# A walk over pairs of edge tiles in attention, and an edge stage written out with one radial addition moved

**Profiler page.** How to read it: one execution, slowest core, us unless ns; L and a number is a source line. 1 busy time by engine, 2 the same in 40 slices (tenths; PEclk the granted TensorE clock), 3 DMA queues, 4 the chain that set the end, 5 groups by cost and what they waited for, 6 DMA issues and landing times. The chain is left out here.

```text
span 1987.4 us, 36805 instructions
## 1 busy us (share of the span) xinstructions
PE 1608.9 (81%) x8653; PEld 1301.4 (65%) x8654; DVE 1563.5 (79%) x3831; ACT 1080.1 (54%) x3858; POOL 1195.4 (60%) x1236
## 2 busy tenths in 40 slices
PE   1759998999998999677957777777777774779996
PEld 0448877877787788654546565556556653679986
DVE  4849998999999899785459999999999998632221
ACT  0349888888888898242155444444444421434443
POOL 0068878877787887000067777777777742067764
PEclk9759999999999999888989999999999996599998
DMA  3255555555555555002266666666666663358884
GB/s 96 96 164 157 163 152 147 165 152 152 156 163 147 151 161 138 7 25 98 94 184 193 186 176 177 179 178 177 177 179 175 172 171 107 131 151 207 212 202 104
DMA packets 123082, 299.07 MB, mean 150 GB/s; under 512 B 19927, under 2 KB 46966, under 8 KB 122742
## 3 DMA queue, kind: packets, MB, share of 16 engines
q0 software_dynamic: 76672, 229.81, 42.9%
q1 hardware_dynamic: 45078, 66.86, 10.4%
q10 hardware_dynamic: 1120, 0.23, 0.1%
HBM read 267.57 MB, written 30.20 MB: 150 GB/s over the span
## 5 line engine op out<-in xcount | busy, mean ns | idle before, releaser
L1299 POOL DMA_INDIRECT att_G<-vq,k_src_s x424 | 463.5, 1093 | 252.0 <-issue 114.0
L682 POOL DMA_INDIRECT edges_G<-tab,k_src_i x400 | 399.0, 998 | 199.3 <-issue 96.3
L1467 PE MATMUL att_ps_a<-att_G,k_X 128*128 128x264 f32 x848 | 221.0, 405 | 78.4 <-DVE att_G L1374 78.4
L813 PE MATMUL edges_ps_a<-edges_ring,edges_hot 128*128 x848 | 257.4, 385 | 2.2 <-DVE edges_hot L626 2.2
L1467 PEld LDWEIGHTS att_ps_a<-att_G,k_X 128*128 128x128 f32 x848 | 156.5, 194 | 121.9 <-DVE att_G L1374 96.3
L1428 PE MATMUL att_ps_k<-l_K,att_hotT 128*128 x848 | 210.6, 392 | 28.4 <-ACT att_hotT L1503 19.2
L814 PE MATMUL edges_ps_a<-edges_ring,edges_hot 128*128 x848 | 207.2, 326 | 0.0
L1503 ACT ACTIVATE att_hotT<-att_ps_t 128x512 f32<-128x512 f32 x106 | 63.3, 597 | 263.7 <-PE att_ps_t L1420 263.7
L1428 PEld LDWEIGHTS att_ps_k<-l_K,att_hotT 128*128 128x128 f32 x848 | 155.6, 193 | 58.3 <-issue 40.5
L759 DVE TENSOR_TENSOR l_acc<-l_acc,edges_ps_a 128x256 f32 x424 | 174.7, 412 | 23.6 <-PE edges_ps_a L814 21.3
L1383 DVE TENSOR_TENSOR l_acc<-l_acc,att_ps_a 128x264 f32 x424 | 177.7, 419 | 19.7 <-DVE l_acc L1383 13.1
(11 more groups left out here) (374 smaller groups left out, 3569.4 us busy)
## 6 DMA issues: line engine op xcount, KB each, us to landing
l_acc<-in_W SPq DMA_DIRECT2D x56, 512.0 KB, 4.5
att_G<-vq,k_src_s POOLq DMA_INDIRECT x424, 3.7
tab<-nodes_row SPq DMA_DIRECT2D x25, 256.0 KB, 2.2
edges_G<-tab,k_src_i POOLq DMA_INDIRECT x400, 3.7
vq<-qkv_row SPq DMA_DIRECT2D x25, 256.0 KB, 2.0
l_W<-in_W SPq DMA_DIRECT2D x1, 4096.0 KB, 16.8
k_X<-in_x SPq DMA_DIRECT2D x1, 3200.0 KB, 14.3
xs<-k_X SPq DMA_DIRECT2D x1, 3200.0 KB, 10.9
```

Source lines behind the costliest of these rows:

```text
L682: e.indirect_dma_start(out=G[:, b, j, :], out_offset=None, in_=d["tab0"], in_offset=bass.IndirectOffsetOnAxis(ap=cols(k["src_i"], g * GT + ...
L813: e.matmul(ps_a[j][:, 0:D], hot[:, b % 2, j, :], cols(flat, slot, D), start=True, stop=False)
L1299: e.indirect_dma_start(out=G[:, (g % NB) * GT + j, :], out_offset=None, in_=d["vq"], in_offset=bass.IndirectOffsetOnAxis(ap=k["src_s"][:, ...
L1467: e.matmul(ps_a[s % 4][:, 0:A], hot[:, g % 12, j, :], G[:, (g % NB) * GT + j, 0:A], start=True, stop=True).then_inc(sum_ps, 1)
```

**Timings so far.**

- median of 3 runs: 1990.56 us (1986.41 to 1993.02)
- profiled execution, its own time: 1989.09 us
- its span in the profile: 1987.4 us
- busy over the span: TensorE 81%, VectorE 79%, GpSimd 60%, ScalarE 54%

**Task.**

```python
# layer 0, on edges: x0 the 64 scalars, x1 the 64 vectors of a node, sh1 the edge's direction
dot = jnp.einsum('eum,em->eu', x1, sh1) / SQ3
out0 = (x0 @ w00 + dot @ w11) * INV_TP
out1 = (jnp.einsum('eu,uv->ev', x0, w01)[:, :, None] * sh1[:, None, :] + jnp.einsum('eum,uv->evm', x1, w10)) * INV_TP
...
act = jax.nn.softmax(full, axis=-1)
msgs = act * tp2_flat
agg = jax.ops.segment_sum(msgs, dst, num_segments=atom_feature.shape[0])
return atom_feature + agg
# layer 1, attention over the edges of each node
scores = jnp.einsum('ehd,ehd->eh', q[src], k[dst]) / jnp.sqrt(jnp.asarray(DIM_OUT, dtype=x.dtype))
m = jax.ops.segment_max(scores, dst, num_segments=n)
e = jnp.exp(scores - m[dst])
z = jax.ops.segment_sum(e, dst, num_segments=n)
p = e / jnp.maximum(z[dst], 1e-16)
out = jax.ops.segment_sum(v[src] * p[:, :, None], dst, num_segments=n)
```

**Patch.** The edge stage's three loops become straight code. The first of the two radial additions moves from GpSimd to VectorE, and VectorE's order in a group is changed: the sums of a block are added two in this group and two in the next. ScalarE has two of its steps swapped. Attention gets a walk of its own in which the two steps of a pair of edge tiles always meet the same node tile: 448 steps in 112 blocks. TensorE sums the pair in PSUM, and VectorE adds two sums a block instead of four. The new walk is found between the layers, in the block that also adds the layer's sums to the nodes; setup no longer finds the source indices and keys of the old walk, and keeps the two transposed tables for it.

```diff
                 def direct(g):
 
-                    e.wait_ge(xm_ok, g + 1)
-                    wait(e, xr_ok, g)
-                    e.tensor_tensor(xs[:, :, :], xm[:, g % 2, :, 0, :], xm[:, g % 2, :, 1, :], ALU.add).then_inc(xs_ok, 1)
                     e.wait_ge(xs_ok, g + 1)
                     e.tensor_tensor(G[:, g % GB, :, 64:128], xs[:, :, :], xm[:, g % 2, :, 2, :], ALU.add).then_inc(xr_ok, 1)
...
+                def halved(g, b):
+
+                    e.wait_ge(xm_ok, g + 1)
+                    wait(e, xr_ok, g)
+                    e.tensor_tensor(xs[:, :, :], xm[:, b % 2, :, 0, :], xm[:, b % 2, :, 1, :], ALU.add).then_inc(xs_ok, 1)
+
...
-                def body(it, last=False):
+                def body(it, to, last=False):
                     for b in range(UN):
                         g = it * UN + b
-                        fixed = isinstance(g, int)
-                        first = fixed and g < 2
-                        more = not (last and b + 2 >= UN)
-                        if more:
+                        if not (last and b + 2 >= UN):
                             turn(g + 2, (b + 2) % UN, it + 1 if b + 2 >= UN else it)
-                        to = [] if first else walk_values(nc, e, k, "walk_n", g - 2)
-
-                        def single(j):
-                            if not first:
-                                add(g - 2, j, to[j])
-                        single(0)
+                        older, to = to, (walk_values(nc, e, k, "walk_n", g - 2) if g > 1 else None)
+                        if older:
+                            add(g - 3, 2, older[2])
+                        if not (last and b + 2 >= UN):
+                            halved(g + 2, b)
+                        scalar_sum(g, b)
+                        if older:
+                            add(g - 3, 3, older[3])
                         divisor(g)
-                        single(1)
                         weights(g, b)
-                        scalar_sum(g, b)
                         turned(g, b)
+                        if to:
+                            add(g - 2, 0, to[0])
                         if not (last and b == UN - 1):
                             largest(g + 1)
-                        single(2)
-                        if not (fixed and g == 0):
+                        if g > 0:
                             hots(g - 1, b - 1)
+                        if to:
+                            add(g - 2, 1, to[1])
                         scalar_part(g)
-                        single(3)
-                turn(0, 0, 0)
-                turn(1, 1, 0)
+                    return to
+                for g in range(2):
+                    turn(g, g, 0)
+                    halved(g, g)
                 largest(0)
-                body(0)
-                with e.Fori(1, NI - 1) as it:
-                    body(it)
-                body(NI - 1, last=True)
+                to = None
+                for it in range(NI):
+                    to = body(it, to, last=it == NI - 1)
                 hots(NG - 1, NG - 1)
+                for j in (2, 3):
+                    add(NG - 3, j, to[j])
                 for blk in range(NG - 2, SB):
...
-                body(0)
-                with e.Fori(1, NI - 1) as it:
-                    body(it)
-                body(NI - 1, last=True)
+                for it in range(NI):
+                    body(it, last=it == NI - 1)
                 for blk in range(NG - 2, SB):
...
                         exps(g)
+                        if not end:
+                            hidden(g + 1, (b + 1) % UN)
                         if not (isinstance(g, int) and g == 0):
                             crossed(g - 1, (b - 1) % UN)
-                        if not end:
-                            hidden(g + 1, (b + 1) % UN)
                         weighted(g)
...
-NQ = -(-STEPS // SS)
+STEPS1 = ET + 2 * (NT - 1)
+SB1 = -(-STEPS1 // GT)
+NQ = -(-STEPS1 // SS)
 NB = 10
...
                 def added(g, to, j):
                     if g >= 0:
                         wait(e, scaled, 2 * (g // 4))
-                        s = g * GT + j
+                        s = g * 2 + j
                         e.wait_ge(sum_ps, s + 1)
                         e.wait_ge(acc_ok, s + 1)
-                        a = place(acc, to[j], A)
+                        a = place(acc, to[2 * j], A)
...
                     to = walk_values(nc, e, k, "walk_n", c) if c >= 0 else None
-                    if g < SB:
+                    if g < SB1:
                         scored(g)
                     added(c, to, 0)
                     if chain and i < 2:
                         (local, carried)[i](q)
-                        added(c, to, 1)
-                    if g < SB:
+                    if g < SB1:
                         summed(g)
-                    if chain and i < 2:
-                        added(c, to, 2)
-                        if i == 1:
-                            shifted(q)
-                    else:
-                        added(c, to, 1)
-                    if 0 <= b < SB:
+                    if chain and i == 1:
+                        shifted(q)
+                    if 0 <= b < SB1:
                         message(b)
-                    if not (chain and i < 2):
-                        added(c, to, 2)
-                    added(c, to, 3)
+                    added(c, to, 1)
                     if chain and i == 2:
                         rescaled(q)
-                e.wait_ge(acc_ok, SB * GT + 1)
+                e.wait_ge(acc_ok, SB1 * 2 + 1)
...
                 def aggregated(g):
-                    for j in range(GT):
-                        s = g * GT + j
-                        if j == 0:
-                            e.wait_ge(msg_ok, g + 1)
+                    e.wait_ge(msg_ok, g + 1)
+                    for j in range(2):
+                        s = g * 2 + j
                         wait(e, acc_ok, s - 2)
-                        e.matmul(ps_a[s % 4][:, 0:A], hot[:, g % 12, j, :], G[:, (g % NB) * GT + j, 0:A],
-                                 start=True, stop=True).then_inc(sum_ps, 1)
+                        for i in range(2):
+                            x = e.matmul(ps_a[s % 4][:, 0:A], hot[:, g % 12, 2 * j + i, :], G[:, (g % NB) * GT + 2 * j + i, 0:A],
+                                         start=i == 0, stop=i == 1)
+                        x.then_inc(sum_ps, 1)
...
-def add_acc0(nc, k):
+def between_layers(nc, k):
+
     with ExitStack() as ctx:
-        s = Mem(nc, ctx, "add0").sem("s")
-        block = ctx.enter_context(nc.Block())
-
-        @block.vector
-        def _(e):
-            X, acc = k["X"], k["acc0"]
-            e.tensor_tensor(X[:, :, 0:64], X[:, :, 0:64], acc[:, :, 0:64], ALU.add)
-            for m in range(3):
-                e.tensor_tensor(X[:, :, 64 + m:256:3], X[:, :, 64 + m:256:3], acc[:, :, 64 + 64 * m:128 + 64 * m], ALU.add)
-            e.engine_nop().then_inc(s, 1)
+        m = Mem(nc, ctx, "pairs")
+        step_i, half_i = m.sb("step_i", [P, 4], I32), m.sb("half_i", [P, 4], I32)
+        step, half, odd, tcol, edge = (m.sb(n, [P, 4]) for n in ("step", "half", "odd", "tcol", "edge"))
+        hit = m.sb("hit", [P, ET // 2])
+        tbc, nbase = m.sb("tbc", [P, 4, P]), m.sb("nbase", [P, 512])
+        pick, dst1 = m.sb("pick", [P, 4, SW]), m.sb("dst1", [P, 512])
+        ps_e, ps_k, ps_z = (m.ps(n, [P, 512]) for n in ("ps_e", "ps_k", "ps_z"))
+        numbered, own, spread, edge_ps, picked, found_ps = (m.sem(n) for n in ("numbered", "own", "spread", "edge_ps", "picked", "found_ps"))
+        with nc.Block() as block:
+            @block.gpsimd
+            def _(e):
+                e.iota(step_i[:, :], pattern=[[P, 4]], base=0, channel_multiplier=1).then_inc(numbered, 1)
+
+            @block.vector
+            def _(e):
+                n = [0]
+
+                def link(ins):
+                    ins.then_inc(own, 1)
+                    n[0] += 1
+                    e.wait_ge(own, n[0])
+
+                e.wait_ge(numbered, 1)
+                e.tensor_copy(step[:, :], step_i[:, :])
+                link(e.tensor_single_scalar(half_i[:, :], step_i[:, :], 1, ALU.arith_shift_right))
+                link(e.tensor_copy(half[:, :], half_i[:, :]))
+                link(e.scalar_tensor_tensor(odd[:, :], half[:, :], -2.0, step[:, :], ALU.mult, ALU.add))
+                for c in range(4):
+                    link(e.tensor_scalar(hit[:, :], k["ends2"][:, :], half[:, c:c + 1], 0.0, ALU.is_le, ALU.add,
+                                         accum_out=tcol[:, c:c + 1]))
+                link(e.scalar_tensor_tensor(edge[:, :], tcol[:, :], 2.0, odd[:, :], ALU.mult, ALU.add))
+                e.tensor_copy(tbc[:, :, :], edge[:, :].unsqueeze(2).to_broadcast([P, 4, P])).then_inc(spread, 1)
+                X, acc = k["X"], k["acc0"]
+                e.tensor_tensor(X[:, :, 0:64], X[:, :, 0:64], acc[:, :, 0:64], ALU.add)
```

(67 more changed lines are left out.)

**Outcome.** Change in run time: -3.2%.

The changed kernel takes 1925.58 us (median of 4 runs, 1919.31 to 1928.83) against 1988.91 us for the one before (4 runs): a ratio of 0.9675, 95% interval 0.9648 to 0.9702. It is 63 us faster; 45 us were forecast. The profiled execution took 1927.62 us, its span is 1925.9 us.

A forecast was written before the change was run, and what follows sets the result against it. It took GpSimd, with TensorE close behind, to pace the edge stage, and VectorE, then GpSimd after the change, to bound attention. Sum: 39 + 16 - 10 = 45 us less, about 1945 us, between 1905 and 1978.

The forecast's parts named there:

- GpSimd's addition was worth 10 us in the forecast: Edge stage: taking 0.74 us from GpSimd shortens a group by about 0.1 us until TensorE binds, 10 us in 100 groups.
- The loops were worth 29 us: Edge stage: VectorE waits 3.2 us on issue at each of nine loop turns; straight code saves 29 us.
- The new order was worth nothing in the forecast: Edge stage: the prediction gave no term to the changed order of VectorE's sums and ScalarE's steps.
- The forecast of the edge stage (39 us): Edge stage: 10 us from the moved addition and 29 us from the loops, 39 us less.
- VectorE would take the addition: Edge stage: VectorE fits the 0.41 us addition, since its tiny operations seem stretched while GpSimd works.
- The strongest way to a slower time: VectorE's operations stay stretched, edge group 6.9 us, attention gains nothing, new chain costs 15 us: about 2000 us; slower 0.07.
- GpSimd would bind attention: Attention: with fewer VectorE additions GpSimd binds; 448 gathers end where 424 did, some 617 us after the start.
- the shorter lead and drain: Attention: what is saved is the lead of two or three blocks and a shorter drain, about 16 us.
- The chain between the layers at 10 us: Between the layers: some 25 more VectorE operations and two TensorE lookups in series, set against setup's loss, 10 us more.

**Why the forecast was right in its direction and short in its size.**

**Main cause.** Most of the 63 us comes from one addition of 0.74 us a group in the edge stage that was moved from GpSimd to VectorE: that alone, in the kernel before, took 44 us off the whole (ratio 0.9781, 0.9764 to 0.9797), and putting it back on GpSimd in the changed kernel gave 38 us back. Attention gained 28 us in the trace and finding its new walk cost 12 us; with the walk alone the whole kernel took 12 us less (1977.99 against 1990.10 us), some 7 us short of what the stages of the traces add up to, and why stays open. In attention VectorE, busy for 96 of 100 us, had set the pace. With two additions fewer a block buffers came free earlier: from 1100 to 1500 us GpSimd waited 6.4 us for them instead of 29.7, its gathers took 1044 ns on average instead of 1108, and less remained to be done behind the last of them.

Why the addition cost so much has two readings. GpSimd's queue had no slack in a steady group. But VectorE had no gap above 0.2 us there either, and it was held up by GpSimd: two operations on 4 and 12 elements a partition took 0.65 and 0.54 us on average from 300 to 700 us, and 0.16 and 0.21 us with the addition moved. In that stretch of the kernel before, and then with the addition alone moved (count, busy us, mean ns, idle before):

```profile
L713 DVE SCALAR_TENSOR_TENSOR edges_z<-edges_ex,edges_zs 128x4 f32<-128x4 f32 x59 | 38.2, 648 | 0.0
...
L725 DVE TENSOR_TENSOR edges_rr<-l_r,edges_enr 128x12 f32<-128x12 f32 x58 | 31.4, 542 | 3.6 <-DVE edges_enr L722 2.0
```

```profile
L728 DVE TENSOR_TENSOR edges_rr<-l_r,edges_enr 128x12 f32<-128x12 f32 x62 | 13.2, 212 | 3.7 <-DVE edges_enr L725 2.0
...
L716 DVE SCALAR_TENSOR_TENSOR edges_z<-edges_ex,edges_zs 128x4 f32<-128x4 f32 x62 | 9.7, 157 | 0.0
```

That is 0.82 us less for 0.42 us of addition more, and the difference of 0.40 us is about that by which the steady group got shorter (6.50 to 6.12 us). No run separates GpSimd's own time from what it held up on VectorE.

**GpSimd's addition was worth 10 us in the forecast.** This step failed. It said: GpSimd needs 6.49 us a group, TensorE 6.37 us, so only 0.1 us a group is to be had. Moved alone the addition gave 41 us of the edge stage (713.6 to 672.5 us). Both halves were wrong. TensorE's 6.37 us was busy time divided by groups, and it held waits: with the addition moved, the same matmuls took 6.12 us a group. And GpSimd's price was not 6.49 us: in the kernel before with only its loops written out, most groups ran in a rhythm of about 6.05 and 7.28 us in turn, with TensorE waiting at its transposes for GpSimd's second addition. What can set this off is a stall of GpSimd itself, found three times in each of the seven edge stages traced; in the kernel before (start, duration, instruction, idle before):

```profile
295.86 0.96 POOL L682 DMA_INDIRECT edges_G<-tab,k_src_i  x1
298.59 0.96 POOL L682 DMA_INDIRECT edges_G<-tab,k_src_i  x1 [1.77 <-issue]
```

The distances between radial products around it were 6.50, 6.03, 7.23, 7.15 and 7.21 us, until the next loop turn; in the changed kernel the same stall costs two groups of 6.51 and 6.54 us instead of 6.36 us, and no more. What causes the stall isn't shown.

**The loops were worth 29 us.** Taken by themselves they weren't: straight code alone saved 5 us (ratio 0.9975, 0.9961 to 0.9990). The stalls at the turns are real (seven turns back; the forecast also counted entry and exit, which show none), but the step assumed that the groups between them stay at 6.5 us. With loops a run of 7.2 us groups ended at the next turn, and the groups behind it took 6.5 us again; in straight code, with the addition still on GpSimd, the slow rhythm lasted for 25 groups and more, twice until GpSimd's next stall ended it, and took back what the turns gave. That a turn or a stall puts the engines back in step is read from the distances of two traces each, not tried by itself. With the addition moved first, straight code saved 22 us of the edge stage (672.5 to 650.4 us).

**The new order was worth nothing in the forecast.** It cost 19.5 us: with the addition moved and straight code, the old order of the sums and of ScalarE's steps gave a stage of 650.4 us, the new order 669.9 us. With the old walk in attention that kernel took 1927.54 us in all, as little as the changed one. In the changed kernel's trace TensorE's weight load waits for ScalarE's copy of the transposed inputs in each of 61 groups (10.5 us from 300 to 700 us), and a pair of its aggregating matmuls starts just as the last of the split sums ends. The timeline of the changed kernel:

```profile
522.01 0.41 DVE L751 TENSOR_TENSOR l_acc<-l_acc,edges_ps_a 128x256 f32 x1
522.55 0.30 PEld L807 LDWEIGHTS edges_ps_a<-edges_ring,edges_hot 128*128 128x128 f32 x2
522.59 0.66 PE L807 MATMUL edges_ps_a<-edges_ring,edges_hot 128*128 x2
...
525.09 0.57 ACT L871 ACTIVATE edges_XT<-edges_ps_x 128x512 f32<-128x512 f32 x1
525.71 0.30 PEld L822 LDWEIGHTS edges_ps_x<-edges_XT,l_WH 128*128 128x128 f32 x2 [0.16 <-ACT edges_XT L871]
```

That these waits are the 19.5 us is argued, not shown. A second reading stands in the same trace: one gather a group now starts just after VectorE's comparison of two SBUF operands and lasts 1.40 us.

```profile
524.79 0.68 DVE L615 TENSOR_TENSOR edges_hot<-k_iota,k_dstep 128x512 f32<-128x512 f32 x1
...
524.89 1.40 POOL L668 DMA_INDIRECT edges_G<-tab,k_src_i  x1 [0.30 <-issue]
```

From 300 to 700 us the gathers took 1123 ns on average, and 1028 ns in the old order, so GpSimd's queue is full again. The changed kernel, then the old order:

```profile
L668 POOL DMA_INDIRECT edges_G<-tab,k_src_i x252 | 282.9, 1123 | 70.6 <-issue 70.6
```

```profile
L679 POOL DMA_INDIRECT edges_G<-tab,k_src_i x261 | 268.3, 1028 | 72.6 <-issue 65.0
```

Against this reading speaks that no engine waited for GpSimd in that stretch; no run tried it. Nor was it separated which of the two new orders, VectorE's or ScalarE's, costs how much.

The forecast of the edge stage (39 us) thus came near the measured 43.7 us by luck, by three errors that nearly cancel: the addition gave 41 us of the stage instead of 10, the loops 22 instead of 29, and the order, put at nothing, took 19.5 back.

**VectorE would take the addition.** Right: it took 0.42 us there, and VectorE's tiny operations, long beside a busy GpSimd, shrank. One of them, on 4 elements a partition, took 659 ns on average over the whole stage before and 168 ns after. The strongest way to a slower time, that these operations would stay long, did not come about.

**GpSimd would bind attention.** Right, but the pace of its gathers was mis-sized. Waits from 1100 to 1500 us in the changed kernel:

```profile
POOL att_G L1291 <- issue: 84.1, 276, 0.3
...
DVE att_G L1308 <- DMA att_G<-vq,k_src_s: 20.4, 26, 2.1
...
POOL att_G L1291 <- PE att_ps_a L1452: 6.4, 21, 0.3
```

In the kernel before, the last of these lines was:

```profile
POOL att_G L1299 <- PE att_ps_a L1467: 29.7, 32, 1.6
```

GpSimd, which had waited 29.7 us in that stretch for TensorE to free its buffers, now waits 6.4 us, and VectorE waits for gathers. The forecast took 1.39 us a gather from the time in which the ring was being filled; over the stage it was 1.34 us (598.8 us for 447 distances), so the gathers took 599 us and not 617. Taking a quarter of the gathers away brought attention from 639.4 to 598.3 us with VectorE 97% busy: that is where VectorE's limit lies, some 40 us below. The rate depends on when gathers meet VectorE's weighting of the values, a product of two operands in SBUF. The kernel before shows the worst case, a gather that starts 0.03 us after the start of such a product and lasts 2.00 us instead of 0.95:

```profile
1212.10 1.22 DVE L1374 TENSOR_TENSOR att_G<-att_G 128x1024 f32<-128x1024 f32 x1
1212.13 2.00 POOL L1299 DMA_INDIRECT att_G<-vq,k_src_s  x1 [0.30 <-issue]
```

With a reduction of equal length in the product's place the longest gather was 1.19 us and attention took 603.2 us. The Trainium skill, "SBUF — State Buffer", section "Who interferes with whom", states that a VectorE instruction with two SBUF inputs contends with a GpSimd instruction that reads SBUF, and that a reduction does not; these runs agree. The same section names `tensor_tensor` among the operations that did not hold up a GpSimd DMA in its probe; for the indirect gathers here it did, and the measurement decides. What follows the start of the last gather fell from 50 to 40 us (1616.1 to 1665.7, and 1562.1 to 1602.1 us). So of the 28 us the rate gave 19, where the forecast had none, and the shorter lead and drain 10, where it had 16.

**The chain between the layers at 10 us.** Right: 12.2 us more there, 2.9 us less in setup, together 9.3 us.

**What to carry to other kernels.**

Ask of each engine in a stage not only how long it works in a round but whether it ever waits. One that never does is the first suspect for the pace, but only a suspect: in the changed kernel's edge stage GpSimd waits for no other engine, and yet none is shown waiting for it. Taking work from it is the test, and what that gives can be far from the distance to the next engine's busy time (44 us here for one addition, 10 us forecast), because that busy time may hold waits and because engines that run side by side can hold each other up. Price the parts of a change together where one removes a wait at which the engines had fallen back into step, and look again at the order of the instructions once the bottleneck has moved.

**What had not been expected of the hardware.**

- A GpSimd gather is held up for as long as a VectorE product of two SBUF operands still runs: in attention of the changed kernel all 82 gathers listed that start from 0.02 us before the product to 1.05 us into it end 0.80 to 0.84 us after the product does, and so last up to 2.05 us instead of 0.95. The 71 that start 0.14 to 0.55 us before it took 0.94 or 0.95 us.
- It works in the other direction too. In the kernel before, from 180 to 720 us, VectorE's product on 12 elements a partition started during GpSimd's second addition in 64 of 79 groups and ended 0.01 to 0.04 us after it each time, 0.46 to 0.71 us long instead of 0.17:

```profile
555.89 0.73 POOL L674 TENSOR_TENSOR edges_G<-edges_xs,edges_xm 128x256 f32<-128x256 f32 x1
555.94 0.71 DVE L725 TENSOR_TENSOR edges_rr<-l_r,edges_enr 128x12 f32<-128x12 f32 x1
```

- GpSimd's queue stood still for 1.65 to 1.94 us three times in each of the seven edge stages traced, 154 to 175 us apart, without waiting for another engine.
